# One product w in twelve made by GpSimd in a selective-scan kernel

### What is the reference?

```python
xn = _layernorm(x)
# inside the layer, xh = conv and projection of rmsnorm(xn), 16 heads of 64 (d), 48 states (s)
dt = softplus(dt_x @ dt_proj_w.T + dt_proj_b)
A = -exp(A_log)
def step(h, inp):
    dt_t, b_t, c_t, u_t = inp
    a_bar = jnp.exp(dt_t[..., None] * A[None, :, None, :])
    h = a_bar * h + (dt_t * u_t)[..., None] * b_t[:, :, None, :]
    y_t = jnp.einsum('bhds,bhs->bhd', h, c_t)
    return (h, y_t)
# y @ out_proj, + residual, rmsnorm, silu(gate) * up, down, + residual -> s
g = silu(quantized_linear(xn))
out = s * g
```

### What does the change do?

Of the two w instructions of every second d, the second one now makes two tiles and not three. The third (the sixth tile of that d, the last of a group of twelve) is made by GpSimd as an instruction of its own, issued behind its m of the eighth tile of the twelve. A new semaphore `wp` counts these; the scan of the twelfth tile, the loads that overwrite `dur` and the writes that overwrite `bcl` wait for it too. There are 128 of these GpSimd products.

```diff
@@ q_dma, dtr and dur of a later d
             q.wait_ge(s["w"], 2 * (dd - 2))
+            if dd >= 4:
+                q.wait_ge(s["wp"], (dd - 2) // 2)
@@ def v_w(v, G)
+        n = 2 if G % 4 == 3 else 3
         v.tensor_tensor(
-            out=sl(wb, (g % 2) * 3072, 3072).rearrange("p (a b) -> p a b", a=3),
-            in0=AP(dur, (dd % 3) * TN, [[3 * TN, 128], [0, 3], [1, TN]]),
-            in1=sl(bcl, ((c % 2) * 12 + t3) * TN, 3072).rearrange(
-                "p (a b) -> p a b", a=3),
+            out=sl(wb, (g % 2) * 3072, n * TN).rearrange(
+                "p (a b) -> p a b", a=n),
+            in0=AP(dur, (dd % 3) * TN, [[3 * TN, 128], [0, n], [1, TN]]),
+            in1=sl(bcl, ((c % 2) * 12 + t3) * TN, n * TN).rearrange(
+                "p (a b) -> p a b", a=n),
             op=ALU.mult).then_inc(s["w"], 1)
@@ def v_scan(v, J)
+        if J % 12 == 11:
+            v.wait_ge(s["wp"], J // 12 + 1)
@@ new
+    def g_w(g, dd):
+        g.wait_ge(s["rdu%d" % (dd % 3)], 16 * (dd // 3 + 1))
+        g.tensor_tensor(out=sl(wb, 3072 + 2 * TN, TN),
+                        in0=sl(dur, (dd % 3) * TN, TN),
+                        in1=sl(bcl, ((dd // DH % 2) * 12 + 5) * TN, TN),
+                        op=ALU.mult).then_inc(s["wp"], 1)
@@ gpsimd_program
             g_m(g, J)
+            if J % 12 == 7:
+                g_w(g, J // NT)
```

More of the change, by code:

```diff
@@ L598, in q_tail @@
                 q.wait_ge(s["w"], NT_ALL // 3)
+                q.wait_ge(s["wp"], NC * DH // 2)
                 q_tail_y(q, 1)
@@ L1289, in a_rest @@
                     a.wait_ge(s["w"], 128 * (c - 1))
+                    a.wait_ge(s["wp"], DH // 2 * (c - 1))
                 if i == 0 and c == 1:
```

### What did one profiled run look like?

How to read it: one execution, slowest core, us unless ns; L and a number is a source line. 1 busy time by engine, 2 the same in 40 slices (tenths; PEclk the granted TensorE clock), 3 DMA queues, 4 the chain that set the end, 5 groups by cost and what they waited for, 6 DMA issues and landing times.

```text
span 5473.0 us, 51815 instructions; the slowest of 8 cores (5416.8 to 5473.0 us)
## 1 busy us (share of the span) xinstructions
PE 3247.7 (59%) x10435; PEld 1197.2 (22%) x10640; DVE 4861.8 (89%) x2946; ACT 2810.0 (51%) x4280; POOL 3325.5 (61%) x1596
## 2 busy tenths in 40 slices
PE   3853564733564756557456475766766856733489
PEld 2311221300221312222122131222222312200133
DVE  3169999999999999999999999999999999999623
ACT  3545767745766644444576775445444444434211
POOL 3036767677767666666676766666666666677400
PEclk9975685955685978788668597777766778755678
DMA  7644657622444444444334344344443444421335
GB/s 89 137 129 90 106 139 93 146 56 60 83 119 73 125 110 104 119 106 108 91 79 123 75 126 108 106 119 113 106 111 104 114 110 104 111 53 48 89 129 166
DMA packets 299621, 571.55 MB, mean 104 GB/s; under 512 B 59504, under 2 KB 116720, under 8 KB 298672
## 3 DMA queue, kind: packets, MB, share of 16 engines
q1 hardware_dynamic: 298032, 551.43, 40.6%
q0 software_dynamic: 1280, 16.78, 2.8%
HBM read 502.31 MB, written 99.37 MB: 110 GB/s over the span
## 4 chain that ended last, share of the span: by engine, by line
DVE 46%; issue 22%; PE 13%; ACT 11%; DMA 4%; SPq 1%; POOL 1%; DVEq 1%; ACTq 0%; POOLq 0%
DVE hb L1770 36%; DVE wb L1752 6%; ACT pa L1418 5%; PE pg L803 4%; PE pa L941 1%; PE py L948 1%; PE pa L963 1%; ACT cy L1423 1%; DMA g_xsc<-nat 1%; POOL mb L1850 1%; DMA wst<-g_op 1%; PE pg L876 1%; PE pg L829 1%; DVE ba L1622 1%; PE pg L816 1%
## 5 line engine op out<-in xcount | busy, mean ns | idle before, releaser
L1850 POOL TENSOR_TENSOR mb<-hb,bcl 128x1024 bf16<-128x1024 f32 x1536 | 3264.9, 2126 | 1788.1 <-DVE wb L1752 1522.9
L1418 ACT ACTIVATE pa<-dtr,cols 128x1024 f32<-128x1024 f32 x1536 | 1713.5, 1116 | 1969.4 <-DVE hb L1770 1961.6
L1004 PE MATMUL py<-mb,sel 128*128 128x512 bf16 x3005 | 1186.7, 502 | 1447.1 <-POOL mb L1850 1367.6
L1770 DVE TENSOR_TENSOR_SCAN hb<-pa,cy,wb 128x1024 f32<-128x1024 f32 x768 | 1760.1, 2330 | 33.1 <-ACT pa L1418 28.9
L1770 DVE TENSOR_TENSOR_SCAN hb<-pa,wb 128x1024 f32<-128x1024 f32 x768 | 1709.2, 2268 | 42.7 <-ACT cy L1423 40.0
L1752 DVE TENSOR_TENSOR wb<-dur,bcl 128x3072 bf16<-128x3072 bf16 x512 | 931.5, 1819 | 12.2 <-DMA dur<-g_du 12.2
L1004 PEld LDWEIGHTS py<-mb,sel 128*128 128x128 bf16 x3072 | 274.8, 106 | 2287.3 <-issue 2206.6
L876 PE MATMUL pg<-ba,wst 128*128 128x512 bf16 x1501 | 459.3, 463 | 231.0 <-DVE fa L1615 161.8
L829 PE MATMUL pg<-ba,wst 128*128 128x512 bf16 x1250 | 324.4, 404 | 112.0 <-ACT fa L1309 101.8
L876 PEld LDWEIGHTS pg<-ba,wst 128*128 128x128 bf16 x1536 | 165.3, 113 | 517.7 <-issue 460.6
L889 PE MATMUL pg<-ba,wst 128*128 128x512 bf16 x752 | 226.9, 465 | 39.5 <-ACT fa L1354 37.2
(11 more groups left out here) (187 smaller groups left out, 2768.3 us busy)
## 6 DMA issues: line engine op xcount, KB each, us to landing
dtr<-g_dt SPq DMA_DIRECT2D x256, 512.0 KB
dur<-g_du SPq DMA_DIRECT2D x256, 256.0 KB
wst<-g_gu SPq DMA_DIRECT2D x128, 512.0 KB, 3.8
wst<-g_dn SPq DMA_DIRECT2D x64, 512.0 KB, 6.1
wst<-g_bcw SPq DMA_DIRECT2D x96, 256.0 KB, 4.0
fa<-x SPq DMA_DIRECT2D x32, 512.0 KB, 11.0
g_xn<-fa SPq DMA_DIRECT2D x32, 512.0 KB, 20.7
wst<-g_pw SPq DMA_DIRECT2D x64, 256.0 KB, 6.2
```

The costliest lines, as they stand in the source:

```text
L1004: i = t.matmul(out=sl(py, hf * 512, 512), lhsT=sl(sel, d8 * 128, 128), rhs=sl(mb, (J % 4) * TN + hf * 512, 512), start=first, stop=last, s ...
L1418: a.activation(out=sl(pa, (J % 2) * TN, TN), in_=sl(dtr, (dd % 3) * TN, TN), func=AF.Exp, scale=col(C_A + ti)).then_inc(s["exp"], 1)
L1770: v.tensor_tensor_scan(out=sl(hb, (J % 3) * TN, TN), data0=sl(pa, (J % 2) * TN, TN), data1=sl(wb, (g % 2) * 3072 + (j % 3) * TN, TN), init ...
L1850: g.tensor_tensor(out=sl(mb, (J % 4) * TN, TN), in0=sl(hb, (J % 3) * TN, TN), in1=sl(bcl, ((c % 2) * 12 + 6 + ti) * TN, TN), op=ALU.mult). ...
```

### How long did it take before?

| | |
|---|---|
| time before, median of 3 | 5446.49 us (5435.32 to 5458.12) |
| profiled execution, its own time | 5474.69 us |
| its span (slowest core, core 6) | 5473.0 us |
| spans of all cores | 5416.8 to 5473.0 us |
| VectorE (DVE) busy | 4861.8 us, 89% |
| GpSimd (POOL) busy | 3325.5 us, 61% |
| TensorE (PE) busy | 3247.7 us, 59% |
| ScalarE (ACT) busy | 2810.0 us, 51% |
| VectorE busy from 700 to 4900 us | 784.58 of 800, 971.37 of 1000, 969.95 of 1000, 1370.22 of 1400 us |

### What was expected?

The prediction took VectorE, about 98% busy between 700 and 4900 us, to bound the kernel. Holds of 192 us minus 73 us saved gave +119 us, less some 10 us: likeliest 5555 us, range 5455 to 5630 us.

### Did it help?

Run time went up by 1.4%.

The kernel took 5518.28 us (median of 4, 5513.62 to 5538.03) against 5447.65 us before (now with a fourth execution): ratio 1.0137, 95% interval 1.0104 to 1.017, 71 us slower.

What follows compares the result with a forecast made beforehand.

Steps and rivals of the forecast that it cites:

- VectorE's time is the path where the change acts: Between 700 and 4900 us VectorE is busy about 98% and sets the time; GpSimd, at 61%, mostly idles waiting for w.
- The block taken from w is worth 73 us: In every fourth w one of three blocks goes: about 0.57 us, times 128, 73 us of VectorE, all on the path.
- The GpSimd product takes as long as an m, 2.13 us: Each of 128 new GpSimd products was estimated at 2.13 us, as both are two-input products of 128x1024.
- A w issued during an m is held nearly to its end: VectorE's w and GpSimd's m don't run together: issued 0.82 us before an m's end, w took 2.44, not 1.73 us.
- The mean hold is 1.5 us, 192 us in all: Each added product makes a w meet a late m; mean hold 1.5 us, 128 times, 192 us, softened by PSUM work.
- Some 10 us less, where VectorE waits for ScalarE anyway: Deduction of some 10 us from the added time, for places where VectorE waits for ScalarE anyway.
- The rivals: Cheap product or unpunished w would keep most of 73 us, about 5385 us; faster by over 0.5% given 0.13.
- a half-length bf16 product: GpSimd's all-bf16 product takes about half of an m; most of 73 us stays, about 5385 us; no separate chance.
- a w that slips in at no later price: VectorE's w gets in between GpSimd's products without a later bill; most of 73 us stays, about 5385 us; no separate chance.
- lost buffers: Rival set up for the experiments: GpSimd is late and the scans wait for buffers; no chance given.

### Why was the prediction right in direction and too high in size?

Here w is VectorE's product ahead of the scan (three tiles of 1024 steps in one instruction, two inputs from SBUF), and m is GpSimd's product of one scanned tile.

The main cause of the slowdown (71 us by the medians): a w and a GpSimd product do not run at the same time, and between two w GpSimd was already full where VectorE had only scans to run. The added 2.12 us pushed an m under a w. With the product alone, VectorE's w left full, VectorE's busy time rose by 113 us (4861.8 to 4975.3 us); with the short w alone it fell by 66 us, and the kernel took 5380.46 us. Together that is the +47 us of busy time of the changed kernel, and the profiled executions of the two kernels differ by just these 47 us (5474.69 and 5521.59 us). The medians differ by 71 us; the last paragraph of this section is on the rest.

- *VectorE's time is the path where the change acts*: right. The short w alone brought the kernel to 5380 us, 59 us under the median of those executions of the kernel before, on the same chip, in which all cores had a clock of 0.746 or more (5439.5 us).
- *The block taken from w is worth 73 us*: slightly high. It was 60 us in the changed kernel and 66 us alone: a third of an undisturbed w, 0.57 us, overstates it, since the short w measured 1.352 us and the mean full one 1.819 us.
- *The GpSimd product takes as long as an m, 2.13 us*: right, 2.124 us, though its inputs are all bf16. The Trainium skill, page "GPSIMD Engine Reference", section "3.1 Elementwise — side-by-side cycle accounting", puts a two-input `tensor_tensor`, measured there in float32, at about 2.6 cycles an element and gives as the reason that its two inputs take turns in reading. That gives an estimate of 2.2 us for 1024 elements at the page's 1.2 GHz, and the trace agrees.
- *A w issued during an m is held nearly to its end*: right, and shown from both sides. A w behind a started m took 3.19 us, not 1.78; a product issued 0.13 us after a w took 3.64 us, not 2.12. Two memsets of 1.7 us, issued 0.12 us after a w in place of the product, ran beside the w of 1.78 us and cost nothing (ratio 0.9982, 0.994 to 1.0025), while the same memsets ahead of the ninth tile's m cost 117 us by the medians. By the Trainium skill, page "SBUF — State Buffer", section "Who interferes with whom", a VectorE instruction with two SBUF inputs contends with a GpSimd instruction that reads SBUF, and not with one that only writes it; these runs agree. The scan, with pa in PSUM, stayed at 2.33 and 2.27 us beside running products.
- *The mean hold is 1.5 us, 192 us in all*: this is the step that failed, a term sized too high. The held time that the change added was 65 us in the full w and 38 us in background operations ahead of them: 103 us, or 0.8 us for each of the 128 products. The prediction had named the order that came about (VectorE gets in between the two products, and the late m meets the next w) and given it the same bill; the bill was smaller. In a dense stretch, where VectorE runs only scans and w, the w came as the product ended, and the m behind it took 3.75 us. Then GpSimd started an m every 2.09 us and VectorE a scan every 2.25 us, so that part of the lateness was made up, and the next w was held for 1.40 us. In 41 of the 127 places where two w follow a product, both had only scans ahead of them, and there the two together lost 1.2 us in the mean. Where VectorE had two operations on PSUM between the scans, a w took 2.53 us, a hold of 0.8 us. Where a reduction and two small operations (1.66 us) stood ahead of the next w, GpSimd had caught up, and that w took 1.76 us: no hold.
- *The background operations* weren't in the sum: five of them too read two operands from SBUF, stand at the same spot ahead of w, and took 38 us of the holds. One of them took 2.43 us, not 0.69, and the w behind it ran unheld.
- *Some 10 us less, where VectorE waits for ScalarE anyway*: not seen. The scans' idle time behind ScalarE was 78 us after and 71 us before.
- *The rivals*: a half-length bf16 product did not come about; a w that slips in at no later price was seen only where other work stood ahead of the next w. Scans waited for m only 6.0 us in all, against 2.9 us before, so lost buffers are no cause.

The forecast was +109 us. The held time of 103 us less the 60 us of the block, with 4 us spread over other operations, gives VectorE's +47 us; the measured medians give +71 us. The profiled executions leave nothing between the two: they differ by 47 us, with 611 us of VectorE idle time in each. So the other 24 us come with the choice of executions: the profiled one of before lay 27 us over its median, that of after 3 us. In each of the four executions of the changed kernel one die had a granted clock of 0.713 to 0.740 in the mean; the cores of the other die, at 0.744 to 0.747 in the mean, ended at 5472 to 5481 us, 43 to 52 us over the 5429 us of the die at 0.749 in the profiled execution of before. This fits a cost of the lower clock, but no run shows it as the cause, and whether the change itself lowers the clock or chance did isn't settled. That the medians lie nearer to the forecast than the mechanism does is luck.

### What carries over to other kernels?

Idle time of GpSimd under a VectorE instruction with two SBUF inputs is no free time for work that reads SBUF: count both as one resource, and move work only if the sum of the two between synchronizations still fits. A write-only instruction (a memset) can go there, in that very place; one tile earlier the same two memsets cost VectorE 132 us of busy time, more than the product's 113 us. Before moving a block from a bound engine to an idle one, ask what the idle engine was waiting for.

### What did the runs show of the hardware beside this?

- A w issued at 1547.69 us, 0.01 us before a GpSimd product ended and 0.04 us after the recorded start of the m behind it, ran at once in 1.73 us, and the m took 3.75 us, not 2.13: VectorE can get in between two GpSimd instructions that stand back to back. Issued 0.5 us into an m, the w took 3.23 us.
- Executions of the unchanged kernel whose cores were all granted a clock of 0.746 or more took 5432.91, 5439.5 and 5443.1 us on the chip of the experiments; with one die near 0.69 to 0.71 they took 5490 to 5509 us. The short w alone had all cores at 0.748 or more in all four executions (5379.12 to 5385.58 us); whether the edit has a part in that is open. This spread widened the intervals.
- GpSimd memsets of 800 and 1024 bf16 elements per partition took about 0.76 and 0.95 us, each under half of the 2.12 us of a product of 1024.
